# GpSimd waits for the last feed-forward low part between two splits of query weights

### What does this kernel compute?

```python
xn = layernorm(x)                                  # x: (8, 256, 512)
q, k, v = xn @ wq, xn @ wk, xn @ wv                # 32, 8, 8 heads of 128
q, k = rope(q), rope(k)
scores = q @ k.T * 128 ** -0.5                     # masked to 0 <= i - j < 128
attn = softmax(scores) @ v @ wo
gate, up = xn @ (gate_t * gate_s).T, xn @ (up_t * up_s).T     # 1792 wide
ffn = (silu(gate) * up) @ (down_t * down_s).T
out = x + attn + ffn
```

### What was edited?

GpSimd's three splits of the weights of group 1 were a loop. Now it does the keys and the first query heads, waits until the semaphore of VectorE's `h_low` has counted all seven rounds, and then does the last query heads. The work itself, its operands and its order on each engine stay as they were.

```diff
             for u in range(UNITS):
                 times_sin(u)
-            for u in range(UNITS):
-                piece_low("qk", 1, u)
+            piece_low("qk", 1, KEYS)
+            piece_low("qk", 1, QUERIES_A)
+
+            pool.wait_ge(h_lo_done, PAIRS)
+            piece_low("qk", 1, QUERIES_B)
             for piece in range(2):
                 piece_low("v", 1, piece)
             pool.wait_ge(tables_loaded, 32)
```

### What does the profiler show before the change?

One profiled execution on the slowest core, in us unless ns is written; L12 is line 12 of the kernel. 1 busy time (PEld: TensorE's weight loads), 2 busy tenths in 40 slices (PEclk: granted clock), 3 DMA queues, 4 the chain that ended last, 5 costly groups with the idle time before them and its releaser, 6 DMA issues.

```text
span 214.1 us, 3882 instructions; the slowest of 8 cores (210.6 to 214.1 us)
## 1 busy us (share of the span) xinstructions
PE 205.8 (96%) x1359; PEld 184.2 (86%) x1359; DVE 155.5 (73%) x405; ACT 134.3 (63%) x304; POOL 129.5 (60%) x85
## 2 busy tenths in 40 slices
PE   7699999999996999999999999999999999999994
PEld 2498888999985898899899899899889989989784
DVE  2757577876667788799599579849939958985642
ACT  2459688778795738586666556838557655754620
POOL 1406000000089476999799798798798979759610
PEclk9799999999999699999999999999999999999999
DMA  5999999999646990182065047018205500000002
GB/s 134 257 339 323 330 359 321 341 276 194 213 148 235 287 335 2 34 315 95 3 224 220 0 153 292 0 31 314 100 0 196 201 2 2 3 0 0 0 3 98
DMA packets 6790, 34.12 MB, mean 159 GB/s; under 512 B 880, under 2 KB 1392, under 8 KB 3824
## 3 DMA queue, kind: packets, MB, share of 16 engines
q1 hardware_dynamic: 6768, 33.83, 47.6%
HBM read 33.31 MB, written 0.52 MB: 158 GB/s over the span
## 4 chain that ended last, share of the span: by engine, by line
PE 93%; DVE 3%; DMA 2%; issue 1%; POOL 0%; ACT 0%; SPq 0%; DVEq 0%
PE bank L501 27%; PE bank L597 19%; PE bank L409 12%; PE bank L375 11%; PE bank L438 7%; PE bank L567 3%; PE bank L553 3%; PE bank L545 3%; DMA acc<-x 2%; PE bank L569 2%; PE bank L575 2%; DVE h_lo L864 1%; PE bank L420 1%; PE bank L577 1%; PE bank L382 1%
## 5 line engine op out<-in xcount | busy, mean ns | idle before, releaser
L1088 POOL TENSOR_TENSOR qk_lo<-raw,qk_hi 128x1024 fp32r<-128x1024 f32 (+1 forms) x23 | 47.6, 2086 | 38.8 <-ACT qk_hi L700 38.8
L409 PE MATMUL bank<-xt_hi,gu_hi 128*128 128x256 f32 x112 | 27.7, 287 | 0.0
L501 PE MATMUL bank<-xt_hi,qk_hi 128*128 128x256 f32 x160 | 26.8, 291 | 0.0
L501 PE MATMUL bank<-xt_lo,qk_hi 128*128 128x256 f32 x160 | 25.3, 280 | 0.0
L501 PE MATMUL bank<-xt_hi,qk_lo 128*128 128x256 f32 x160 | 25.2, 279 | 0.0
L409 PE MATMUL bank<-xt_lo,gu_hi 128*128 128x256 f32 x98 | 23.6, 279 | 0.0
L501 PEld LDWEIGHTS bank<-xt_hi,qk_hi 128*128 128x128 f32 x160 | 22.6, 195 | 0.7 <-issue 0.3
L957 DVE TENSOR_TENSOR at_lo<-bank,at_hi 128x512 fp32r<-128x512 f32 x16 | 11.0, 688 | 15.6 <-ACT at_hi L745 15.6
L735 ACT ACTIVATE s_late<-s_late,negmax 128x128 f32<-128x128 f32 x32 | 12.6, 395 | 14.9 <-DVE negmax L934 14.9
L700 ACT ACTIVATE qk_hi<-raw 128x1024 fp32r<-128x1024 f32 (+1 forms) x23 | 21.0, 925 | 1.5 <-PE bank L501 1.5
L501 PEld LDWEIGHTS bank<-xt_lo,qk_hi 128*128 128x128 f32 x160 | 21.8, 190 | 0.0
(11 more groups left out here) (164 smaller groups left out, 549.6 us busy)
## 6 DMA issues: line engine op xcount, KB each, us to landing
raw<-qk SPq DMA_DIRECT2D x7, 1280.0 KB, 6.7
raw<-wo SPq DMA_DIRECT2D x8, 1024.0 KB, 5.7
raw<-gate_up SPq DMA_DIRECT2D x7, 1024.0 KB, 12.7
raw<-down SPq DMA_DIRECT2D x7, 512.0 KB, 13.5
raw<-qk SPq DMA_DIRECT2D x5, 256.0 KB, 6.1
raw<-wv SPq DMA_DIRECT2D x2, 512.0 KB, 10.2
raw<-wv SPq DMA_DIRECT2D x1, 1024.0 KB, 5.9
acc<-x SPq DMA_DIRECT2D x2, 256.0 KB, 3.6
```

Source lines behind the costliest of these rows:

```text
L409: nc.tensor.matmul(ff_bank(r, which)[:, f * SEQ:(f + 1) * SEQ], gu_hi[:, r % 2, 2 * which + f, kb * P:(kb + 1) * P], x_part[:, kb, :], sta ...
L501: mm = nc.tensor.matmul(unit_bank(u)[:, h, :], w[:, tile, kb * P:(kb + 1) * P], x_part[:, kb, :], start=(n, kb) == (0, 0), stop=(n, kb) == ...
L1088: nc.gpsimd.tensor_tensor(lo[:, tiles, :], raw[:, slot_of((kind, n)), tiles, :], f32(hi[:, tiles, :]), ALU.subtract).then_inc(w_lo_done[ki ...
```

### What were the times without the change?

| | |
|---|---|
| median of 3 runs | 216.09 us (215.85 to 216.37) |
| the profiled execution: its own time, span of its slowest core | 215.96 us, 214.1 us |
| spans of cores 0 to 7 | 212.8, 214.1, 212.8, 211.4, 211.1, 210.6, 213.1, 212.3 us |
| mean granted TensorE clock of cores 0 to 7 | 0.991, 0.984, 0.992, 1.0, 1.0, 1.0, 0.991, 0.99 |
| TensorE matmuls busy | 205.8 us (96%) |
| VectorE, ScalarE, GpSimd busy | 155.5, 134.3, 129.5 us |

### Faster or slower?

New time over old: 0.9841, so faster.

| | before | changed |
|---|---|---|
| median | 216.08 us (215.85 to 216.37, 4 runs) | 212.05 us (211.83 to 213.04, 4 runs) |
| ratio | | 0.9841, 95% interval 0.9811 to 0.9872 |
| span of the slowest core of the profiled execution | 214.1 us | 210.0 us |
| mean granted clock of cores 0 to 7 | 0.984 to 1.0, five of them under 1.0 | 1.0 on all |

The kernel became 4.0 us (1.6%) faster.

A forecast was written before the change was run, and what follows sets the result against it. The prediction took TensorE to bound the kernel, in one gap before its last down projections. From 216.1 us it took 2.0 for the wait and 1.6 for the clock, added 0.1, giving 212.6 us, range 211.7 to 214.0.

The forecast's parts named there:

- The long low part: VectorE's last low part of the hidden values, 2703 ns beside GpSimd's splits; predicted to return to about 0.69 us.
- The wait of 2.0 us: TensorE's gap before its last down projections, waiting for the last low part; predicted to go, gaining 2.0 us.
- The clock: Eight down matmuls after the gap, 3.43 us against 1.84 the round before; predicted 1.6 us gain without the gap.
- GpSimd's lateness: GpSimd's later query and value splits delay normalisations to near 76.6; 0.1 us in the sum, at most half a microsecond.
- The forecast's own terms, 67.0, 2.6 and 5.15 us: GpSimd's last query split begins near 67.0, takes about 2.6; two value splits take 5.15, predicted to end near 74.5.
- The sum: Whole kernel: 216.1 - 2.0 - 1.6 + 0.1 = 212.6 us.
- The rival: Low part stays 2.7 us for a non-GpSimd reason, time about 216.5 us; no own chance, same 0.03, slower 0.03.

### Why was the prediction right?

The forecast was 212.6 us, in a range of 211.7 to 214.0, and the median was 212.05 us (216.08 before). The main cause of the gain is that VectorE's last low part of the hidden values no longer runs beside a GpSimd split. It took 0.69 us instead of 2.70 us on every core. TensorE's wait of 2.0 us for it disappeared on seven cores and became 1.1 us on the eighth, and with it went the lower clock that had followed the wait on five cores.

- *The long low part was read as VectorE held by a GpSimd instruction until it ends.* Right. With GpSimd's split begun 0.6 us ahead of it, the low part took 2.29 us; with the value splits cut in halves it took 1.62 us; with the wait moved so that a query split ended just before it, 0.69 us. The Trainium skill, page "SBUF — State Buffer", section "SBUF: two separate sides", says that a VectorE operation with two SBUF inputs and a GpSimd operation that reads SBUF take the shared ports in turn, each for a whole instruction. By that page the traces agree: the low part took 0.69 us alone and 2.70 us behind a split.
- *The wait of 2.0 us goes.* Right on seven of eight cores: on core 1, between the starts of the down matmuls of round six and of the last ones TensorE took 4.49 us, before 6.49 us. On core 0 it took 5.76 us, 1.13 us of it a wait for a low part that was short but began late. The query weights had landed late there, and ScalarE was behind with its high parts; the forecast had no such term, and it happened on this core alone.
- *The clock, which fell after the idle stretch, gives 1.6 us back.* Right in its mechanism, off in one size. With the old gap kept but filled with nine matmuls of zeros, the granted clock stayed at 1.0 and the kernel took 1.5 us less than before (ratio 0.9929). The down matmuls went from 3.43 to 2.08 us, not to 1.84 us as forecast from the round before; the kernel before took 2.06 to 2.08 us for them too, on the three cores whose clock did not fall. A further 0.2 us came from the projections behind them, 7.01 instead of 7.22 us. On core 1 all that lies behind the start of the last down matmuls shrank by 1.51 us (145.03 to 143.52).
- *GpSimd's lateness costs 0.1 us, at most half a microsecond.* It cost nothing that can be seen. The stretch from the last down matmuls to the end is 143.43 us on a core of the kernel before whose clock did not fall, and 143.52 us on core 1 of the changed one. The normalisations ended at 75.45, about 1.1 us earlier than forecast (76.6), of which 0.69 us is this core's earlier arrival (below) and most of the rest splits that were not held up. The forecast's own terms, 67.0, 2.6 and 5.15 us, add up to 74.75 for the end of the value splits, not to 74.5. On core 1 the margin is used up, though: the second normalisation ended 0.02 us before the transposes began.
- *The sum.* The forecast gain was 3.5 us. On core 1 the wait (2.00) and the clock with what is behind it (1.51) came to just that, but the spans differ by 4.2 us (214.1 to 209.9). The other 0.69 us came before the change acts: core 1 reached the sixth round's down matmuls at 62.58 before and at 61.89 after. That was no part of the forecast, and that the measured time is 0.6 us under the forecast shows no further gain of the change. Why the early part took less time was not tried. The granted clock between 5.35 and 10.70 us was 0.75 before and 1.00 after, and it was 0.74 on a core of the kernel with halved splits that reached the same point at 62.45. But the clock can't be all of it: with the gap filled, a core reached that point only at 63.01 and had 1.00 in that stretch.
- *The rival, that the low part is slow for a reason other than GpSimd and the time ends near 216.5 us.* It was shown false, by the halved splits above all: nothing but the size of GpSimd's instructions was changed, and the low part went from 2.70 to 1.62 us.

### What carries over to other kernels?

When one instruction of a group is several times longer than its median, look at what the other engine runs at that moment. Then look at whether its end releases TensorE. Holding the engine with slack back for one instruction, or cutting that engine's instructions into smaller ones, both recovered over 3 us here (216.08 to 212.05 us, and a ratio of 0.9842). What matters is which instruction is in progress when the critical one starts. A short idle gap on TensorE costs more than its own length when the granted clock falls behind it, here 1.5 us on top of 2.0: price both.

### What did the runs show of the hardware?

In these traces the one that starts first holds the other. In the changed kernel on core 0 VectorE's cast of the down weights happened to start at 59.68, just ahead of GpSimd's split at 59.70; on core 1 the split was already under way when the cast began. VectorE and then GpSimd of core 0, and last VectorE of core 1, whose GpSimd is shown above:

```profile
59.68 0.70 DVE L827 CAST d_hi<-raw 128x1024 fp32r<-128x1024 int32 x1 [0.74 <-DVE flags L831]
```

```profile
59.70 4.18 POOL L1088 TENSOR_TENSOR qk_lo<-raw,qk_hi 128x512 fp32r<-128x512 f32 x2 [39.63 <-ACT qk_hi L700]
```

```profile
60.62 2.50 DVE L827 CAST d_hi<-raw 128x1024 fp32r<-128x1024 int32 x1 [0.75 <-DVE flags L831]
```

The cast took 0.70 us on core 0, and GpSimd's two splits 4.18 us; on core 1 the cast took 2.50 us and the splits, begun at 58.91, 3.66 us. The start order of core 0, only 0.02 us apart, was seen on this one core. A VectorE copy with one of its inputs in PSUM was not held: the one at 67.16 on core 1, 0.85 us into the query split that ran from 66.31 to 68.71, took 0.43 us, where the sixteen of this kernel took 0.42 to 0.43.

The clock did not always follow the gap. An idle stretch of 2.0 us was followed by a fall in the next matmuls on five of eight cores, one of 1.6 us (GpSimd waiting for the hidden values) on none of 16, and one of 0.9 us (value splits halved) on none of 16; nor did it fall behind the 1.1 us on core 0 of the changed kernel. In the two traces with the 1.6 us stretch the clock went to 0.81 some 5 us later, at about 73 us, on 12 of the 16 cores, and stayed there. In one of them these were cores 0, 1, 6 and 7. Whether the stretch has a part in that is open.
